# A transformer block with windowed attention and experts: the order of work on all engines laid anew, with 4 idle matrix products in place of 37

**Profiler page.** The page is one execution under the profiler, slowest core; times in us unless marked ns, Lnnn a source line. Parts: engine busy times, 40 slices in busy tenths (PEclk is TensorE's granted clock), DMA queues, the critical chain, the costliest instruction groups (busy, mean ns, idle before and its releaser), DMA issues.

```text
span 330.7 us, 5605 instructions; the slowest of 8 cores (325.5 to 330.7 us)
## 1 busy us (share of the span) xinstructions
PE 306.1 (93%) x2098; PEld 217.1 (66%) x2098; DVE 195.4 (59%) x447; ACT 125.9 (38%) x236; POOL 52.6 (16%) x66
## 2 busy tenths in 40 slices
PE   7499998999899997998997999997999999999996
PEld 3486977976668566665652535554568687788884
DVE  0754273367652566678855776497476489376361
ACT  1331532142262333335554544443656045063340
POOL 1630001111000011001100185010601420404000
PEclk9797997699998799999999999999999999999999
DMA  6938858309876080286007493000000000000000
GB/s 152 294 82 195 188 124 188 80 12 200 175 166 170 0 190 3 62 194 132 2 0 171 126 292 70 2 0 3 1 0 2 1 34 0 1 34 0 35 0 32
DMA packets 21837, 28.20 MB, mean 85 GB/s; under 512 B 4157, under 2 KB 11827, under 8 KB 21811
## 3 DMA queue, kind: packets, MB, share of 16 engines
q1 hardware_dynamic: 21427, 27.75, 35.5%
q10 hardware_dynamic: 384, 0.10, 0.1%
HBM read 7.78 MB, written 1.05 MB: 27 GB/s over the span
## 4 chain that ended last, share of the span: by engine, by line
PE 69%; SPq 14%; DMA 5%; DVE 4%; ACT 4%; issue 3%; POOL 0%; DVEq 0%
PE gen L953 19%; SPq L484 13%; PE st L1043 8%; PE gen L1182 7%; PE sum L1063 7%; PE o L1063 6%; PE gen L1013 4%; DMA stacked<-pack 3%; PE st L953 3%; PE st L1182 2%; DMA probs<-x 2%; PE o L1079 2%; PE gen L1118 2%; PE st L1079 2%; PE gen L1166 2%
## 5 line engine op out<-in xcount | busy, mean ns | idle before, releaser
L659 ACT ACTIVATE probs<-st 128x512 f32<-128x512 f32 (+2 forms) x112 | 61.6, 577 | 76.0 <-PE st L1043 58.8
L759 DVE TENSOR_REDUCE mx<-gen 128x1 f32<-128x512 f32 (+3 forms) x109 | 68.6, 671 | 15.5 <-PE gen L1013 13.1
L1043 PE MATMUL st<-stacked 97*128 97x512 f32 (+3 forms) x184 | 50.4, 358 | 6.5 <-ACT probs L659 4.0
L1043 PEld LDWEIGHTS st<-stacked 97*128 97x128 f32 x184 | 30.7, 199 | 24.4 <-ACT probs L659 11.5
L574 POOL TENSOR_TENSOR xt_lo<-o_n,xt_hi 128x512 fp32r<-128x512 f32 (+2 forms) x12 | 14.3, 1189 | 162.2 <-DVE xt_hi L794 162.2
L1063 PE MATMUL o<-probs,v_sb 128*32 128x512 f32 (+4 forms) x368 | 30.2, 442 | 0.5 <-ACT v_sb L637 0.5
L1063 PE MATMUL sum<-probs,ones 128*32 128x512 f32 (+4 forms) x368 | 30.4, 446 | 0.0
L1013 PE MATMUL gen<-stacked 96*128 96x512 f32 (+1 forms) x80 | 25.0, 376 | 3.2 <-DMA stacked<-pack 2.8
L1182 PE MATMUL gen<-late 128*128 128x256 f32 x108 | 25.1, 381 | 0.0
L1013 PEld LDWEIGHTS gen<-stacked 96*128 96x128 f32 x80 | 14.0, 196 | 11.9 <-DVE mx L759 5.3
L751 DVE SCALAR_TENSOR_TENSOR pack<-gen,bcol,pack 128x512 fp32r<-128x512 f32 x16 | 12.0, 749 | 16.4 <-ACT pack L632 16.4
(11 more groups left out here) (196 smaller groups left out, 555.1 us busy)
## 6 DMA issues: line engine op xcount, KB each, us to landing
stacked<-pack SPq DMA_DIRECT2D x144, 128.0 KB, 2.5
late<-winT SPq DMA_DIRECT2D x3, 768.0 KB, 7.4
late<-rw SPq DMA_DIRECT2D x2, 512.0 KB, 4.8
late<-x SPq DMA_DIRECT2D x1, 1024.0 KB, 6.9
late<-rw SPq DMA_DIRECT2D x1, 1024.0 KB, 9.1
out<-late SPq DMA_DIRECT2D x4, 256.0 KB, 2.1
late<-woutT SPq DMA_DIRECT2D x3, 256.0 KB, 6.8
probs<-x SPq DMA_DIRECT2D x1, 512.0 KB, 7.1
```

What stands on the lines that cost most here:

```text
L659: ac.activation(queries(probs[:, (k - 1) % 2, g * BANK:(g + 1) * BANK]), queries(st[:, g % 2 * BANK:(g % 2 + 1) * BANK]), ACT.Exp, scale=S ...
L759: ve.tensor_reduce(mx[:, slot(number(l, u, hg)), t0:t0 + n], bk[:, 0:n * lev.width].rearrange("p (t k) -> p t k", k=lev.width), AX_X, ALU. ...
L1043: last = te.matmul(st[:, c:c + qv], stacked[0:97, slot(h), 0, g, c0 + kt * P:c0 + (kt + 1) * P], stacked[0:97, slot(h), 1, g, c0:c0 + qv], ...
```

**Old kernel.**

| what | value |
|---|---|
| time, median of 3 | 333.58 us (333.49 to 334.43) |
| the profiled execution: time, span of its slowest core | 332.54 us, 330.7 us |
| spans of the 8 cores | 325.5 to 330.7 us |
| TensorE busy | 306.1 us (93%), 2,098 matrix records |
| of these, idle products of the W words | 74 records, 12.1 + 8.3 us |
| VectorE busy | 195.4 us (59%) |
| ScalarE busy | 125.9 us (38%) |
| GpSimd busy | 52.6 us (16%) |
| chain that ended last: TensorE, SyncE's queue, DMA, VectorE, ScalarE | 69%, 14%, 5%, 4%, 4% |
| mean granted clock, slowest core | 0.963 |

**Task.**

```python
def _mha(x, Win, bin_, Wout, bout):
    qkv = x @ Win.T + bin_
    q, k, v = jnp.split(qkv, 3, axis=-1)          # 8 heads of 32
    scores = jnp.einsum('bqhd,bkhd->bhqk', q, k) * scale
    attn = jax.nn.softmax(scores, axis=-1)
    out = jnp.einsum('bhqk,bkhd->bqhd', attn, v).reshape(B, T, D)
    return out @ Wout.T + bout

def _forward(x, params):
    chunk, cur = 128, x
    for level in range(3):
        stride = chunk - 64
        outs = [_mha(cur[:, i:min(i + chunk, L)], *params[level]) for i in range(0, L, stride)]
        cur = jnp.concatenate(outs, axis=1)[:, :L]
        chunk *= 2
    return cur

def _L0_ffn_ref(X, ...):
    shared = jax.nn.silu(X @ sW1 + sb1) @ sW2 + sb2
    logits = jnp.einsum('btd,ed->bte', X, routing_W) + expert_bias
    activation = jnp.sqrt(jax.nn.softplus(logits))
    top_vals, top_idx = jax.lax.top_k(activation, 2)
    ...
    hdn = jax.nn.silu(jnp.einsum('nd,edh->enh', Xf, rW1) + rb1[:, None, :])
    y = jnp.einsum('enh,ehd->end', hdn, rW2) + rb2[:, None, :]
    routed = jnp.einsum('ne,end->nd', cf, y).reshape(B, T, d)
    return shared + routed

x = x + _L0_attn_ref(_layernorm(x), ...)
x = x + _L0_ffn_ref(_layernorm(x), ...)
```

**Patch.** The string ORDER is written anew. The maxima of a group are dealt out singly, in other sequences, between ST words; projections, sums and values stand at other places too. The W words shrink from 37 idle products to 4. INV and NORM get words of their own (I and N), where they used to follow the last sum and the last value product of a group at once. A1 stands ahead of Q0; PO stands ahead of the first ST. A sum may now come after its value product, and so the exponentials also wait for the sums of two bursts before. In the choice of a PSUM bank, a bank counts as used until the last part of a W2 product.

```diff
--- before.py
+++ after.py
@@ -111,40 +111,24 @@
 
 
 ORDER = """
-T0 T1 W6 K0 Q0 K1 S0.0 S0.1 S0.2 Q1 W1 S0.3 S1.0 S1.1 S1.2 S1.3 M0 A1 C1.0 W1 V00.2 R0 M1 B1 V00.0 R1
-ST K2 ST C1.1 ST Q2 K3 ST S2.0 C1.2 Q3
-ST S2.1 S2.2 S2.3 : C1.3 M2 ST ; S3.0 S3.1 S3.2 R2 W3 S3.3 ST ST
-ST A2 ST M3 W1 ST ST R3 V01.2 : ; : V01.0
-ST ; ST K4 ST ST Q4 : S4.0 S4.1 K5 S4.2 S4.3 Q5 ; C2.0 V10.2 S4.4 S4.5 S4.6 S4.7 W4 M4 S5.0 C2.1 K6 S5.1 S5.2
-  S5.3 R4 Q6
-ST C2.2 S5.4 S5.5 ST S5.6 C2.3 ST S5.7 ST K7
-ST ST : ST ST V11.2 M5 R5 W1 S6.0 V10.0 B2 S6.1
...
-  y1.11 d2 y1.12 b2.0 w2.0 w2.1 l3 b2.1 u3 p3 e3 w2.2 w2.3 q3.0 b2.2 w2.4 q3.1 W3 q3.2 w2.5 c3 b2.3 w2.6 w2.7
-  b2.4 w2.8 y2.00 y2.01 y2.02 d3 y2.10 y2.11 y2.12 b3.0 w3.0 w3.1 b3.1 w3.2 w3.3 b3.2 w3.4 w3.5 b3.3 w3.6 w3.7
-  b3.4 w3.8 y3.00 y3.01 y3.02 y3.10 y3.11 y3.12
+T0 T1 W4 K0 A1 Q0 K1 Q1 S0.0 S0.1 S0.2 S0.3 S1.3 S1.1 S1.2 S1.0 V00.0 M0 V00.2 B1 M1 R0 K2 PO ST ST C1.2 Q2 ST ST C1.1
+: ; I S2.2 N S2.1 S2.3 R1 S2.0 ST ST C1.0 ST ST K3 Q3 M2 C1.3 : ; I R2 A2 N V01.0 S3.3 S3.2 S3.1 S3.0 K4 ST M3 ST Q4
+V01.2 ST ST S4.2 S4.1 S4.0 R3 S4.5 ; : S4.7 S4.3 I S4.4 S4.6 ST ST N K5 ST ST Q5 M4 V10.0 S5.6 : R4 I ; N S5.0 S5.1
+S5.7 C2.0 ST ST K6 Q6 ST V10.2 ST ST S5.4 S5.3 S5.2 S5.5 ST K7 C2.2 M5 ST ST Q7 ; : : R5 ; I ST S6.1 S6.5 S6.2 V11.2
+S6.7 ST ST S6.6 S6.0 S6.3 ST C2.1 ST ST N S6.4 B2 ST M6 ST S7.1 : : R6 I ; ; S7.7 ST S7.2 ST N S7.6 C2.3 ST S7.5 V11.0
+S7.3 S7.0 ST S7.4 K8 ST ST Q8 M7 ST ST : S8.11 S8.3 S8.4 S8.6 : ; S8.10 S8.0 S8.9 R7 S8.8 ST ST I K9 ST Q9 ST ST S8.12
+S8.15 S8.5 : ; S8.2 S8.14 S8.1 S8.7 S8.13 ST ST PR ST V20.2 N M8 R8 : ; I ; N V20.0 S9.11 ST S9.10 ST S9.0 S9.5 S9.4
...
+y1.02 u3 p3 b2.0 w2.0 e3 w2.1 b2.1 w2.2 y1.12 q3.0 b2.2 b2.3 q3.1 w2.3 q3.2 y2.00 w2.4 w2.5 w2.6 y2.10 w2.7 c3 b2.4
+w2.8 y2.11 y2.01 d3 y2.02 b3.0 b3.1 w3.0 w3.1 b3.2 w3.2 w3.3 w3.4 y2.12 b3.3 b3.4 y3.10 w3.5 w3.6 w3.7 w3.8 y3.00
+y3.11 y3.01 y3.02 y3.12
 """
 
 
@@ -155,25 +139,25 @@
     group = lambda h: (h // 4, h // 2 % 2, h % 2)
     fills = {"PR": ("PR",), "P1": ("PW1",), "PO": ("PWO",), "PX": ("PX",)}
     small = dict(a="F1", n="FN", t="T2", l="LG", u="LT", p="TP", e="EX", q="LP", c="CW", d="CT", b="CB", w="W1")
-    steps, heads, summed, weighted, warm = [], 0, 0, 0, 0
+    groups = list(dict.fromkeys(b[:3] for b in bursts))
+    steps, heads, summed, weighted, inverted, normed, warm = [], 0, 0, 0, 0, 0, 0
     for word in ORDER.split():
         kind, at = word[0], word[1:].split(".")
         if word == "ST":
             steps.append((False, ("ST", *bursts[heads // 4], heads % 4)))
             heads += 1
-        elif word in ":;=":
-            if word != ";":
-                h = bursts[summed]
-                summed += 1
-                steps.append((False, ("PS", *h)))
-                if h[3] == len(levels[h[0]].bursts(h[1])) - 1:
-                    steps.append((False, ("INV", *h[:3])))
-            if word != ":":
-                h = bursts[weighted]
-                weighted += 1
-                steps.append((False, ("PV", *h)))
-                if h[3] == len(levels[h[0]].bursts(h[1])) - 1:
-                    steps.append((False, ("NORM", *h[:3])))
+        elif word == ":":
+            steps.append((False, ("PS", *bursts[summed])))
+            summed += 1
+        elif word == ";":
+            steps.append((False, ("PV", *bursts[weighted])))
+            weighted += 1
+        elif word == "I":
+            steps.append((False, ("INV", *groups[inverted])))
+            inverted += 1
+        elif word == "N":
+            steps.append((False, ("NORM", *groups[normed])))
+            normed += 1
         elif word in fills:
             steps.append((True, fills[word]))
         elif kind == "T":
@@ -202,6 +186,7 @@
         else:
             raise ValueError(word)
     assert (heads, summed, weighted) == (4 * len(bursts), len(bursts), len(bursts))
+    assert (inverted, normed) == (len(groups), len(groups))
     return steps
 
 
@@ -261,6 +246,7 @@
 
     bank_no, last_in, latest, used = {}, {}, {}, {b: -1 for b in range(6)}
     bursts_left, burst_seen, first_in = len(st_no), False, {}
+    last_at = {op[:3] if op[0] == "W2" else op: at for at, (is_fill, op) in enumerate(steps)}
     for at, (is_fill, op) in enumerate(steps):
         if op[0] == "ST":
             bursts_left, burst_seen = bursts_left - 1, True
@@ -274,7 +260,7 @@
             if burst_seen and b >= 4 and all(latest.get(m) in first_in for m in mine):
                 last_in[key] = []
             for m in mine:
-                latest[m], used[m] = key, at
+                latest[m], used[m] = key, last_at[key]
             if not burst_seen:
                 first_in[key] = mine
     on_burst_banks = [key for key, mine in first_in.items() if mine[0] >= 4]
@@ -656,6 +642,7 @@
                     if g == 0:
 
                         wait(act, pv_done, k - 2)
+                        wait(act, ps_done, k - 2)
                     ac.activation(queries(probs[:, (k - 1) % 2, g * BANK:(g + 1) * BANK]),
                                   queries(st[:, g % 2 * BANK:(g % 2 + 1) * BANK]),
                                   ACT.Exp, scale=SCALE).then_inc(exp_done, 1)
```

More of the change, by code:

```diff
@@ L113 @@
 ORDER = """
-T0 T1 W6 K0 Q0 K1 S0.0 S0.1 S0.2 Q1 W1 S0.3 S1.0 S1.1 S1.2 S1.3 M0 A1 C1.0 W1 V00.2 R0 M1 B1 V00.0 R1
-ST K2 ST C1.1 ST Q2 K3 ST S2.0 C1.2 Q3
-ST S2.1 S2.2 S2.3 : C1.3 M2 ST ; S3.0 S3.1 S3.2 R2 W3 S3.3 ST ST
-ST A2 ST M3 W1 ST ST R3 V01.2 : ; : V01.0
-ST ; ST K4 ST ST Q4 : S4.0 S4.1 K5 S4.2 S4.3 Q5 ; C2.0 V10.2 S4.4 S4.5 S4.6 S4.7 W4 M4 S5.0 C2.1 K6 S5.1 S5.2
-  S5.3 R4 Q6
-ST C2.2 S5.4 S5.5 ST S5.6 C2.3 ST S5.7 ST K7
-ST ST : ST ST V11.2 M5 R5 W1 S6.0 V10.0 B2 S6.1
-ST S6.2 : ; Q7 ST S6.3 ST S6.4 ST ;
@@ L123 @@
[L123 to L142, removed]
@@ L143 @@
-ST y0.01 q1.1 ST q1.2 ST y0.02 ST : : c1 ; ; d1 y0.10 y0.11 O4 a2 y0.12 n2 b1.0 w1.0 w1.1 O6 W2 b1.1 a3 w1.2 t2
-  w1.3 b1.2 n3 w1.4 w1.5 b1.3 w1.6 l2 u2 p2 W2 e2 q2.0 w1.7 b1.4 q2.1 q2.2 w1.8 y1.00 c2 t3 y1.01 y1.02 y1.10
-  y1.11 d2 y1.12 b2.0 w2.0 w2.1 l3 b2.1 u3 p3 e3 w2.2 w2.3 q3.0 b2.2 w2.4 q3.1 W3 q3.2 w2.5 c3 b2.3 w2.6 w2.7
-  b2.4 w2.8 y2.00 y2.01 y2.02 d3 y2.10 y2.11 y2.12 b3.0 w3.0 w3.1 b3.1 w3.2 w3.3 b3.2 w3.4 w3.5 b3.3 w3.6 w3.7
-  b3.4 w3.8 y3.00 y3.01 y3.02 y3.10 y3.11 y3.12
+T0 T1 W4 K0 A1 Q0 K1 Q1 S0.0 S0.1 S0.2 S0.3 S1.3 S1.1 S1.2 S1.0 V00.0 M0 V00.2 B1 M1 R0 K2 PO ST ST C1.2 Q2 ST ST C1.1
@@ new lines @@
+S8.15 S8.5 : ; S8.2 S8.14 S8.1 S8.7 S8.13 ST ST PR ST V20.2 N M8 R8 : ; I ; N V20.0 S9.11 ST S9.10 ST S9.0 S9.5 S9.4
+ST ST K10 ST ST S9.12 S9.13 Q10 S9.6 ST S9.1 S9.3 : ; ST S9.15 S9.7 ST S9.14 ST S9.9 S9.2 ST S9.8 ST P1 ; : ST ST PX
+M9 K11 ST ST : ; : S10.13 S10.3 I R9 Q11 ST ST V21.0 S10.2 ST S10.11 ST S10.7 S10.9 ; : ST N ST S10.15 S10.10 S10.14
+S10.4 ST ST S10.6 ; S10.0 ST ST S10.12 S10.5 S10.8 ST S10.1 ST : ; M10 S11.4 ST ST S11.1 S11.10 S11.15 ST S11.11 ST
+S11.5 : : ; R10 I ; N S11.2 ST S11.13 ST S11.12 V21.2 ST O0 ST ST a0 S11.9 O2 n0 : ST S11.14 S11.7 ST S11.0 t0 ST a1
@@ new lines @@
+S11.3 ; ST S11.6 ST l0 S11.8 ST ST ; M11 R11 u0 e0 ST n1 p0 q0.0 ST q0.1 : q0.2 ; ST t1 ST c0 : ST ST : ST l1 ST ST I
+; : ST N u1 ST d0 ; ST ST b0.0 p1 w0.0 ST b0.1 w0.1 e1 : ; ST q1.0 ST q1.1 w0.2 ST b0.2 q1.2 w0.3 ST ST w0.4 b0.3
+y0.00 ST : c1 : ; ; I b0.4 N w0.5 y0.10 d1 w0.6 O4 a2 w0.7 w0.8 n2 O6 b1.0 w1.0 y0.01 t2 y0.11 a3 w1.1 b1.1 n3 w1.2 l2
+y0.02 u2 w1.3 y0.12 e2 p2 q2.0 b1.2 w1.4 b1.3 q2.1 b1.4 q2.2 w1.5 y1.10 y1.00 w1.6 c2 w1.7 w1.8 t3 y1.11 y1.01 l3 d2
+y1.02 u3 p3 b2.0 w2.0 e3 w2.1 b2.1 w2.2 y1.12 q3.0 b2.2 b2.3 q3.1 w2.3 q3.2 y2.00 w2.4 w2.5 w2.6 y2.10 w2.7 c3 b2.4
```

**After the run.** Faster: a run takes 10.8% less time than it did.

The kernel takes 297.49 us (median of 10 runs) against 333.51 us before in the same comparison: a ratio of 0.892 (95% interval 0.889 to 0.895), 36 us less. A time is the median of all executions of a kernel; in some of them the cores of one die show a lower clock and a longer span (one of the new kernel's ten took 327.7 us), and the ratios are taken without these.

What follows compares the result with a forecast made beforehand. The prediction took TensorE to bound the kernel. From 333.6 us it subtracted 7.5 us for dropped idle products and 2 us for earlier loads, giving 324 us, with 8 chances in 10 for 314 to 335 us.

Steps and rivals of the forecast that it cites:

- That the kernel became faster: Whole kernel: faster by over 0.3% was given a chance of 0.77, within 0.3% 0.06, slower 0.17.
- That TensorE bounds the kernel and most of the chain runs through it: Where the order acts: TensorE is busy for 306.1 of 330.7 us, and the chain of waits runs mostly through it.
- That 66 records of idle products are worth 14 to 18 us: 33 idle products dropped, two trace records each at 0.22 to 0.27 us: 14 to 18 us of TensorE's time, mostly on the path.
- That about half of this comes back as waits, so 7 to 8 us gained: Where idle products filled waits (first hi/lo split, exponentials, level turns), about half their time returns as waits; 7 to 8 us gained.
- That the dealing anew only fills the places of the idle products: The new order puts scores, sums and projections where idle products filled TensorE's waits; no gain of its own was counted.
- That the twelve loads ahead of Q0 bring 2 us: SyncE's queue: loads hanging on A1 go out before 21 us, bringing the third stack forward by up to 5.5 us; 2 us counted.
- That the clock needs no term: Clock 0.81 from 104 to 122 us with idle products; denser real work may hold it as well, so nothing was counted.
- The feared case, stalls at the turns behind moved norms and inverses, about 339 us: At the turns, waits eat the 14 us and a 0.81 clock for 30 us more costs some 6 us; slower overall: 0.17.

**Why the prediction missed the size.**

The forecast was 324 us, within 314 to 335 us; the kernel took 297.5 us. The main cause of the 36 us is the new order of the same work: with the 33 idle products left in, it alone took the kernel from 333.5 to 311.9 us, and taking them out then gave another 14.4 us. The other way round, taking them out first cost 3.6 us and the new order then gave 39.6 us. That the kernel became faster was forecast, but the greater part of the gain was in none of the forecast's terms.

- **That TensorE bounds the kernel and most of the chain runs through it** was right. The other engines did the same instructions in nearly the same time, and what changed was TensorE's idle time, its idle products, its clock and the spacing of its matmuls.
- **That 66 records of idle products are worth 14 to 18 us** was right as a price: put back into the new order, they cost 14.4 us (311.9 against 297.5 us).
- **That about half of this comes back as waits, so 7 to 8 us gained,** is the first step that failed, and it failed in both orders in different ways. Taken out of the old order alone, the idle products gain nothing: 337.1 us against 333.5 before, 1.1% slower. There TensorE's idle time rose from 20.5 to 30.0 us and the clock's share from 9.3 to 18.3 us (means of the cores; the clock's share is the span times what the granted clock lacks of 1), more than the 15.0 us saved. In the new order nothing comes back: idle time is 10.9 us with 37 products and 10.9 us with 4.
- **That the dealing anew only fills the places of the idle products** is the step that made the miss. It was given no term of its own, and it is the main cause: at 4 idle products the new order takes 297.5 us and the old one 337.1 us, 39.6 us apart; with 37 they are 311.9 and 333.5 us. In the means of the cores those 40 us are 19.1 us of idle time (30.0 to 10.9), 6.8 us of clock (18.3 to 11.5) and 13.9 us of what is left of the span (278.5 to 264.6), the spacing of real matmuls. Of the 19.1 us, 13.4 us are waits for copies into the stack, for maxima and for exponentials (14.7 to 1.3 us). The matmuls are the same, so the 13.9 us can't be work. Part of them is waits that don't count as idle, as the previous matmul's record still runs: ahead of scores, matmuls and weight loads together waited 15.5 us for exponentials in the kernel before, while the matmuls' own idle time shows 4.0 us of it. That all 13.9 us are such waits isn't shown.
- **That the twelve loads ahead of Q0 bring 2 us** failed. The loads did go out between 10.07 and 18.41 us in place of 37.28 to 42.76 us, but the third stack of copies into the stacked operands began at 43.54 us against 42.76 us. The loads no longer held it: the queue stood idle from 40.32 us, and the copies went out right after VectorE had written their source (42.90 + 0.62 us). In its first 50 us the new kernel is not ahead.
- **That the clock needs no term** was nearly right for the whole, 11.5 us against 9.3 us as means of the cores. It was wrong for the parts: without its idle products the old order loses 9.0 us more to the clock, half of what it loses. The Trainium skill, TensorE: Matmul & The Clock Gate, "What's actually happening", says that the throttled clock is the default and that activity releases it; the old order's two runs agree (mean idle time 20.5 and 30.0 us, clock 9.3 and 18.3 us), though no run changed the idle time alone.
- **The feared case, stalls at the turns behind moved norms and inverses, about 339 us,** did not come. Orders that do lose as much exist: with the sums, values, inverses and norms alone at their old places in the new order the kernel took 345.8 us, with the maxima alone back 343.6 us, and with projections, folded weights and the maxima's transposes back 353.7 us. Each is slower than the whole old order with 4 idle products (337.1 us). The new order gains as a whole.

It is shown that the cause is the order as a whole, and that it acts through TensorE: its idle time, its clock and the spacing of its matmuls. It is also shown that the length of VectorE's maxima and of ScalarE's exponentials is not what the old order lost its time to: with the maxima over a quarter of the keys (68.7 to 27.3 us of work) it took 332.8 in place of 337.1 us, with exponentials of a quarter of the queries (61.6 to 29.1 us) 338.5 us. In this last kernel the idle time did fall, by 2.3 us, but the clock took 6.7 us more, and the reason stays open. The gain lies in the attention part behind its first 65 us: the last score record starts 41.2 us earlier in the new order than in the old one with 4 idle products (216.0 and 257.2 us, means of the cores), and the expert part behind it takes as long (74.7 and 73.8 us). Some 17 us of this come at the turn from the first level to the second. The new order up to the 48th of 112 score words and the old one behind it took 314.2 us. Left open is which pairs of words make the gain, as no run tried a pair alone, and what the smaller edits of the program are worth, as no run undid one. A neighbour's wait takes over in part when one is removed: with short maxima the waits for maxima fell by 3.7 us and those for copies rose by 2.5 us.

**What to carry to other kernels.**

Where one list sets the order of work on five engines, price a new order by TensorE's waits and clock under that order, not by the work that is left out: the same 33 idle products cost 14.4 us in the new order and saved 3.6 us in the old. Before taking filler out, ask whether TensorE would stand idle there; if it would, as in the old order here, taking the filler out gains nothing and the clock may fall. And don't judge a dealt order by moving one class of words back: all three such kernels were slower than both whole orders.

**What the runs showed of the hardware that was not expected.**

- The busy share and the granted clock don't go together in every stretch. From 33 to 43 us TensorE is counted busy in all of the 10 us in both kernels, at a clock of 1.00 before (73 records) and 0.66 after (51 records). Full speed is 2.4 GHz and the lower level 1.2 GHz, so a mean of 0.66 is mostly the lower level. In the stretch ahead of it, from 15 to 33 us, TensorE was counted busy for 17.31 us before (clock 0.88) and 17.23 us after (0.64). The two rows of the kernel before, then those of the new one:

```profile
15.00:33.00 18.00, 17.31 (x109) 14.18 (x107) 9.93 (x18) 4.40 (x7) 4.21 (x8) 0.88 0.63 156
33.00:43.00 10.00, 10.00 (x73) 8.92 (x72) 2.91 (x6) 4.86 (x9) 0.00 (x0) 1.00 0.72 159
```

```profile
15.00:33.00 18.00, 17.23 (x99) 16.34 (x99) 8.75 (x15) 3.94 (x6) 0.80 (x5) 0.64 0.66 154
33.00:43.00 10.00, 10.00 (x51) 7.93 (x51) 3.14 (x9) 3.59 (x9) 0.00 (x0) 0.66 0.68 146
```

- Idle time can be paid twice, when the clock follows it. In the two whole orders and the three with one class of words moved, all with 4 idle products, the clock took 11.5, 18.3, 27.4, 29.7 and 34.1 us where the mean idle time was 10.9, 30.0, 30.4, 32.4 and 44.4 us. It is no fixed ratio: with short exponentials it was 25.0 us at 27.7 us of idle time.
- A record of an idle product lasts 379 ns in the median, but the next matmul starts 216 ns after it (8 in 1.73 us, at full clock). A wait of up to 379 - 216 = 163 ns thus shows as no idle time at all. The Trainium skill, TensorE: Matmul & The Clock Gate, "Part 2: What happens when you issue a matmul", explains that the drain of one matmul overlaps the fill of the next, so that the step is shorter than the latency; these two numbers agree.
